# Causal mask added by VectorE instead of a TensorE product, and the high half of z made by ScalarE

**Trace summary.** The page is one execution under the profiler, slowest core; times in us unless marked ns, Lnnn a source line. Parts: engine busy times, 40 slices in busy tenths (PEclk is TensorE's granted clock), DMA queues, the critical chain, the costliest instruction groups (busy, mean ns, idle before and its releaser), DMA issues.

```text
span 1186.4 us, 31430 instructions
## 1 busy us (share of the span) xinstructions
PE 1132.3 (95%) x12104; PEld 841.7 (71%) x12104; DVE 932.1 (79%) x2584; ACT 750.9 (63%) x1068; POOL 598.2 (50%) x307
## 2 busy tenths in 40 slices
PE   6599999999999999999999999999999999999787
PEld 4357777777767768777777867777786867777565
DVE  6677878787787878878787877878787887877796
ACT  2366666666665666666666666666666666666653
POOL 1445555545454555545455554545454545455553
PEclk7999999999999999999999999999999999999999
DMA  5158878698787878788787788888887877977854
GB/s 167 38 96 149 140 141 144 126 145 133 136 140 128 145 122 153 139 147 139 144 136 143 137 139 141 142 142 143 141 137 135 141 139 144 136 128 131 136 106 109
DMA packets 591474, 159.50 MB, mean 134 GB/s; under 512 B 574816, under 2 KB 591328, under 8 KB 591328
## 3 DMA queue, kind: packets, MB, share of 16 engines
q1 hardware_dynamic: 591328, 157.49, 76.2%
HBM read 12.71 MB, written 2.10 MB: 12 GB/s over the span
## 4 chain that ended last, share of the span: by engine, by line
PE 82%; DVE 6%; POOL 4%; DMA 3%; ACT 3%; issue 2%; SPq 0%; ACTq 0%; POOLq 0%; DVEq 0%
PE m_ps L449 12%; PE z_ps L531 9%; PE s_ps L583 9%; PE s_ps L585 9%; PE s_ps L584 9%; PE z_ps L532 9%; PE z_ps L533 9%; PE m_ps L458 7%; POOL p_lo L412 4%; DMA pt_lo<-p_lo 2%; PE o_ps L601 2%; PE o_ps L603 2%; PE o_ps L602 2%; ACT p_hi L711 1%; PE s_ps L589 1%
## 5 line engine op out<-in xcount | busy, mean ns | idle before, releaser
L412 POOL TENSOR_TENSOR p_lo<-prob,p_hi 128x1280 f16<-128x1280 f32 (+15 forms) x256 | 573.1, 2254 | 541.6 <-ACT p_hi L711 296.0
L720 ACT ACTIVATE prob<-s_ps,exp_bias,c_score 128x1280 f32<-128x1280 f32 (+15 forms) x256 | 322.7, 1260 | 146.3 <-POOL p_lo L412 128.4
L531 PE MATMUL z_ps<-pt_hi,v_hi 128*128 128x128 f16 x2176 | 391.0, 219 | 16.4 <-DVE z_lo L963 8.7
L533 PE MATMUL z_ps<-pt_hi,v_lo 128*128 128x128 f16 x2176 | 391.0, 219 | 0.0
L532 PE MATMUL z_ps<-pt_lo,v_hi 128*128 128x128 f16 x2176 | 391.0, 219 | 0.0
L711 ACT CAST p_hi<-prob 128x1280 f16<-128x1280 f32 (+15 forms) x256 | 280.0, 1094 | 14.9 <-DMA pt_hi<-p_hi 13.6
L531 PEld LDWEIGHTS z_ps<-pt_hi,v_hi 128*128 128x128 f16 x2176 | 213.3, 98 | 36.8 <-issue 20.4
L583 PE MATMUL s_ps<-k_hi,q_hi 128*128 128x512 f16 (+3 forms) x640 | 222.7, 348 | 4.7 <-ACT prob L720 3.0
L532 PEld LDWEIGHTS z_ps<-pt_lo,v_hi 128*128 128x128 f16 x2176 | 213.2, 98 | 15.5
L584 PE MATMUL s_ps<-k_lo,q_hi 128*128 128x512 f16 (+3 forms) x640 | 222.8, 348 | 0.0
L585 PE MATMUL s_ps<-k_hi,q_lo 128*128 128x512 f16 (+3 forms) x640 | 220.3, 348 | 0.0
(11 more groups left out here) (138 smaller groups left out, 1788.7 us busy)
## 6 DMA issues: line engine op xcount, KB each, us to landing
pt_hi<-p_hi SPq DMA_TRANSPOSE x256, 3.6
pt_lo<-p_lo SPq DMA_TRANSPOSE x256, 3.7
acc<-in_L_attn_x SPq DMA_DIRECT2D x4, 512.0 KB, 5.7
w_raw<-in_L_attn_W_Q SPq DMA_DIRECT2D x16, 128.0 KB, 2.3
w_raw<-in_L_attn_W_K SPq DMA_DIRECT2D x16, 128.0 KB, 2.2
w_raw<-in_L_attn_W_V SPq DMA_DIRECT2D x16, 128.0 KB, 2.3
w_raw<-in_L_attn_W_O SPq DMA_DIRECT2D x16, 128.0 KB, 2.6
f_raw<-in_L_ffn_factors SPq DMA_DIRECT2D x1, 2048.0 KB, 12.2
```

What stands on the lines that cost most here:

```text
L412: nc.gpsimd.tensor_tensor(out=p_lo[:, pp, 0:w], in0=prob[:, pp, 0:w], in1=p_hi[:, pp, 0:w], op=ALU.subtract).then_inc(p_lo_ready, 1)
L531: mm(z_ps[:, 0:P], v_hi[:, hp, b, :], pt_hi[:, pt, b, :], start=(b == 0), stop=False)
L533: last = mm(z_ps[:, 0:P], v_lo[:, hp, b, :], pt_hi[:, pt, b, :], start=False, stop=(b == n - 1))
L720: nc.scalar.activation(prob[:, pp, 0:w], s_ps[:, :, :].rearrange("p b n -> p (b n)")[:, b0 * BANK:b0 * BANK + w], ACT.Exp, bias=exp_bias[: ...
```

**Timings so far.**

| What | Value |
| --- | --- |
| median of 3 runs | 1191.52 us (1189.13 to 1193.4) |
| the profiled execution | 1188.52 us, span 1186.4 us |
| TensorE matmul busy | 1132.3 us, 95% |
| VectorE busy | 932.1 us, 79% |
| ScalarE busy | 750.9 us, 63% |
| GpSimd busy | 598.2 us, 50% |
| from 100 to 600 us: TensorE, VectorE, ScalarE, GpSimd busy | 495.03, 396.78, 329.36, 258.82 us |
| from 100 to 1100 us: exponential waited for p_lo of GpSimd | 116.3 us, 90 times |
| the same stretch: z_hi waited for the value product | 42.6 us, 65 times |
| mask product, L589 | 256 times |
| z_hi on VectorE, L957 | 256 times, 72.4 us |

**Task.**

```python
def _L0_attn_ref(x, W_K, W_Q, W_V, W_O):
    ...
    scores = jnp.einsum('biph,biqh->biqp', k, q)
    mask = jnp.tril(jnp.ones((pos, pos), dtype=x.dtype))
    masked = scores * mask - jnp.float32(10000000000.0) * (1.0 - mask)
    attn = jax.nn.softmax(masked / jnp.sqrt(jnp.float32(d_head)), axis=-1)
    z = jnp.einsum('biqp,biph->biqh', attn, v)
    z_flat = jnp.transpose(z, (0, 2, 1, 3)).reshape(b, pos, -1)
    out = jnp.einsum('df,bqf->bqd', W_O, z_flat)
    return out
...
x = x + _L0_attn_ref(_layernorm(x, axis=-1), L0_attn_W_K, L0_attn_W_Q, L0_attn_W_V, L0_attn_W_O)
x = x + _L0_ffn_ref(_layernorm(x, axis=-1), L0_ffn_factors, L0_ffn_bias)
```

**Change tried.** The mask product of TensorE into the last block of the scores is gone, and VectorE adds a float32 mask to that block in PSUM before the (second) row maximum. The first half of a split maximum, over the first 1024 columns, is taken as before. The copy z_hi moves from VectorE to ScalarE, where it stands behind the exponential of the same slot; VectorE still makes z_lo, at the same place, and waits for z_hi.

```diff
@@ scores (TensorE)
-                        last = mm(s_ps[:, b0 + b, 0:w], q_lo[:, hp, tq], k_hi[:, hp, ks], start=False, stop=(b < nb - 1))
+                        last = mm(s_ps[:, b0 + b, 0:w], q_lo[:, hp, tq], k_hi[:, hp, ks], start=False, stop=True)
                         if b == 1 and nb > 2:
                             last.then_inc(scores_half, 1)
-                    w = cols - (nb - 1) * BANK
-                    mm(s_ps[:, b0 + nb - 1, w - P:w], ident_b[:, :], mask_b[:, :],
-                       start=False, stop=True).then_inc(scores_done, 1)
+                    last.then_inc(scores_done, 1)
@@ ScalarE
+            def z_hi_half(it, k):
+
+                kv = k - LAG_PV
+                if exists(it, kv):
+                    act.wait_ge(pv_done, tiles(it, kv))
+                    nc.scalar.mul(z_hi[:, par(kv), :], z_ps[:, 0:P], z_down(tile_of(kv))).then_inc(z_hi_ready, 1)
+
...
                     exponentials(it, k)
+                z_hi_half(it, k)
@@ row_max (VectorE)
                     dve.wait_ge(scores_done, tiles(it, k))
+                    v.tensor_tensor(out=s_flat[:, w - P:w], in0=s_flat[:, w - P:w], in1=mask32[:, :],
+                                    op=ALU.add).then_inc(masked, 1)
+                    dve.wait_ge(masked, tiles(it, k))
@@ z_parts (VectorE)
-                if exists(it, kv):
-                    zp, down = par(kv), z_down(tile_of(kv))
-                    dve.wait_ge(pv_done, tiles(it, kv))
-                    v.tensor_scalar(z_hi[:, zp, :], z_ps[:, 0:P], down, None, ALU.mult).then_inc(z_hi_ready, 1)
                 if exists(it, kh):
                     dve.wait_ge(exp_done, tiles(it, kh))
                     v.reciprocal(row_rec[:, par(kh):par(kh) + 1], row_sum[:, par(kh):par(kh) + 1]).then_inc(rec_done, 1)
                 if exists(it, kv):
+                    zp, down = par(kv), z_down(tile_of(kv))
                     dve.wait_ge(z_hi_ready, tiles(it, kv))
```

More of the change, by code:

```diff
@@ L200, in preln_attention_ffn @@
         ident32 = sb("ident32", [P, P], F32)
-        ident_b = sb("ident_b", [P, P], BF16)
-        mask_b = sb("mask_b", [P, P], BF16)
+        mask32 = sb("mask32", [P, P], F32)
         ones32 = sb("ones32", [P, P], F32)
@@ L265, in ffn_banks @@
             return s_ps[:, i % 2, 0:D], s_ps[:, 2 + i % 2, 0:D]
-        CONSTS = 5
+        CONSTS = 4
         x_loaded = [sem(f"x_loaded{c}") for c in range(NC)]
@@ L291, in preln_attention_ffn @@
         scores_half = sem("scores_half")
+        masked = sem("masked")
         max_done = sem("max_done")
@@ L381, in _ @@
         def _(pool):
-            for m in (ident32, ident_b, mask_b):
+            for m in (ident32, mask32):
                 nc.gpsimd.memset(m[:, :], 0.0).then_inc(consts_zero, 1)
@@ L386, in _ @@
             nc.gpsimd.memset(amax[:, :], 0.0).then_inc(consts_ready, 1)
[L387 to L391, removed]
+            pool.wait_ge(consts_zero, 2)
+            nc.gpsimd.affine_select(out=ident32[:, :], in_=ident32[:, :], compare_op=ALU.not_equal, fill=1.0, base=0,
+                                    pattern=[[-1, P]], channel_multiplier=1).then_inc(consts_ready, 1)
+            nc.gpsimd.affine_select(out=mask32[:, :], in_=mask32[:, :], compare_op=ALU.is_ge, fill=-3e38, base=0,
                                     pattern=[[-1, P]], channel_multiplier=1).then_inc(consts_ready, 1)
```

**Effect.** New time over old: 1.0518, so slower.

The change made the kernel slower: 1252.55 us (1250.49 to 1254.41, 4 runs) against 1190.38 us for the kernel before (4 runs), a ratio of 1.0518 with a 95% interval of 1.0487 to 1.0549. The profiled execution has a span of 1248.6 us, 62.2 us more than before.

A forecast was written before the change was run, and what follows sets the result against it. The prediction took TensorE to bound the kernel: 1191.5 us, less 14 us for the mask products, plus 46 us of stalls from z_hi's place, gave about 1223 us, range 1178 to 1268.

The forecast's parts named there:

- the direction: Whole kernel: slower, chance 0.72; faster had 0.2 and within 0.3% had 0.08.
- TensorE bounds the kernel: From 100 to 600 us TensorE is busy 495 of 500 us, so work removed shortens the end and waits lengthen it.
- the forecast 14 us: TensorE's list: 256 mask products of 0.06 us each leave it, a gain of about 14 us.
- the place of z_hi behind ScalarE's exponential: ScalarE's list: z_hi waits for the slot's exponential, so z_lo comes late and TensorE stalls; +46 us in all.
- The stop in tile 15's slot: TensorE wants z_hi and z_lo near 625.8, z_lo would end near 626.6: a stall of 0.7 us.
- A stall of 0.7 us in every second slot: TensorE's stall of 0.7 us, taken for every second slot, would be 0.35 us per slot.
- two such slots: The slots of tiles 15 and 14, whose exponentials looked alike; the first gave the 0.7 us stall.
- The halving: 0.35 us per slot cut to 0.18 us, since a waiting TensorE lets the other engines catch up.
- the forecast 46 us: TensorE's stalls for late z_hi and z_lo: 0.18 us in each of 256 slots, +46 us.
- VectorE's next maximum comes later: VectorE stands at z_lo until the exponential is over, so the next maximum, begun during the exponential before, comes behind it.
- a round of ScalarE and VectorE that limits every slot: Exponential, z_hi, z_lo and masked maximum form a round of about the 4.3 us of a mean slot.
- The way to the other side: ScalarE, idle a third of the time, stops lagging; z_hi arrives in time and only the 14 us gain remains: 1178 us.

**Why the prediction had the direction right and the stops wrong in number and kind.**

- TensorE bounds the kernel, and the products taken out are a gain. Right, but less than the forecast 14 us: with the mask alone moved to VectorE and z_hi left where it was, the kernel took 1180.76 us, a gain of about 9 us. The rest went into waits of TensorE for VectorE (for z_lo 13.1 us against 8.7 us, and 3.3 us for wo_lo, the low half of the output weights, where there was none). In the change as a whole even that is not seen: with z_hi moved alone it took 1247.33 us, with both parts 1252.55 us. A likely reason, not tested by itself, is that a TensorE that waits for the others gains nothing from a shorter list, while the mask add makes VectorE's part longer.
- The main cost was forecast to be the place of z_hi behind ScalarE's exponential. Right, and shown. VectorE then stands 209.8 us at z_lo, and TensorE waits 52.7 us for z_lo in 68 waits where it waited 8.7 us in 8. With z_hi on ScalarE still, but ahead of the exponential, the kernel took 1195.4 us and these waits were 9.5 us. With z_hi alone moved behind the exponential it took 1247.33 us. That is the main cause of the 62 us.
- The stop in tile 15's slot was forecast as 0.7 us, from z_lo's end against the end of tile 0's scores and the projection piece. It measured 0.8 us in the profiled slot.
- "A stall of 0.7 us in every second slot", halved, was the step that failed. The stop does not come in every second slot: 63 of the 68 waits are in four slots of sixteen, at the value products behind tiles 4, 9, 15 and 14. When only these four have z_hi late, the kernel takes 1250.4 us, the whole loss. In tile 13's slot z_hi itself had to wait 0.28 us for the value product, so there the exponential delayed nothing. A small slot behind a large one was not enough for a stop; I had taken two such slots and spread them over half the kernel. The halving, for which I had given another reason, then hid the error: 128 stops of 0.7 us, halved, are the same 45 us as 64 stops of 0.7 us. By the starts of its products, TensorE's stops ahead of value products grew by 45 us (from 11.8 to 57.2 us, counted from 80 us after the start until 75 us before the end). That the forecast 46 us meets this is luck.
- The forecast had no term for projection pieces, the parts of the next head's weights, keys, queries and values that TensorE makes in each slot, and that is why the sum was too small. By the starts of TensorE's products, in the same stretch, they now stop it for 27 us where they did not before: 18.6 us in the piece that turns the next head's weights and 8.8 us in pieces that make keys and queries. 45 and 27 less the 14 us of the mask products are 58 of the 62 us. TensorE's piece that turns the next head's weights waited 16.5 us, from 100 to 1100 us, for scales from VectorE. These were late because a small operation of VectorE was held while GpSimd's p_lo ran, in 11 of 16 heads: mostly w_inv, on four elements a row, for about 2.2 us. Before, w_inv took 0.17 us in each of 16 heads, ahead of that p_lo; now it falls into it. With z_hi ahead of the exponential in the four slots it takes 0.17 us again, and the wait is gone.
- VectorE's next maximum comes later since VectorE stands at z_lo: right as a mechanism, second in size. With z_hi late in the twelve other slots only, the kernel took 1211.2 us, and the largest wait was TensorE's for wo_lo, 18.6 us, behind a maximum that began late. My stronger form, a round of ScalarE and VectorE that limits every slot, is not supported: those twelve slots late cost 21 us over the kernel before, and the four alone cost all.
- The way to the other side, that ScalarE would stop lagging: it did not happen. Before, ScalarE idled 146.3 us ahead of the exponentials, 128.4 us of that until GpSimd delivered p_lo; after, it idled 131.8 us there, 123.9 us of that until VectorE delivered exp_bias; the two engines waited for each other in turn.

Not settled: why the losses of the two complementary kernels (z_hi late in twelve slots, 21 us over the kernel before; late in the other four, 60 us) add up to more than the whole of 62 us. The traces show that the waits trade places (with the twelve late, w_scale's is gone, but wo_lo's and a stop behind tile 6 have come), which fits with one stop giving the others time to catch up, but no run isolates it.

**What to carry to other kernels.**

When an operation moves to an engine with idle time, look at its place in that engine's list: it starts when the instruction ahead of it is done, and each engine that waits for it inherits that instruction's duration and waits. Here one place in ScalarE's list, ahead of the exponential or behind it, was worth 57 us, and the idle third of ScalarE told nothing. To price such a delay, take one whole period (here a head of sixteen slots) and mark, slot by slot, when the waiting engine wants the value and when it is ready; one or two slots times a guessed share give neither the number of stops nor the side chains, such as the next head's scales, that the same delay reaches.

**What the runs showed of the hardware.**

A VectorE operation on four elements a row can be held until an elementwise instruction of GpSimd ends. After the change, w_inv on 128x4 took 2.16 to 2.47 us in 9 of 16 heads (0.17 us in the other seven, and in all 16 before), and each time it ended within 0.03 us of GpSimd's p_lo. With z_hi moved alone and the mask left to TensorE, it hit a neighbour of it in 11 heads, c_out on 128x1. VectorE, then GpSimd:

```profile
637.02 2.59 DVE L798 SCALAR_TENSOR_TENSOR c_out<-w_inv 128x1 f32<-128x1 f32 x1
```

```profile
636.98 2.61 POOL L412 TENSOR_TENSOR p_lo<-prob,p_hi 128x1280 f16<-128x1280 f32 x1 [2.54 <-DMA pt_lo<-p_lo]
```

c_out began 0.04 us after p_lo and ended at 639.61, p_lo at 639.59; elsewhere it takes 0.15 us. The hold is not new with the change: in the kernel before, top_diag on 128x4 took 0.71 us in the 14 heads in which a p_lo ran as it began, ending within 0.03 us of it, and 0.23 us in the other two. The held operations read SBUF alone; row maxima and z_lo, whose large operand comes from PSUM, kept their durations (z_lo 255 to 293 ns in all 256 slots). Reading SBUF alone is not enough: exp_bias on 128x1, a tensor_scalar too, began during a p_lo 113 times after the change and never took more than 0.22 us. The Trainium skill, "SBUF — State Buffer", section "Who interferes with whom", says that tensor_scalar in a 2-port mode, and a VectorE instruction with two SBUF inputs, contend with GpSimd, and that whoever comes first holds the shared pair for its whole instruction. For the held operations this case's traces agree: the held instruction was the one that began second, and it ended with p_lo.
